# Scatters of token rows issued without waiting for the attention's exponentials

**Profiler page.** The page is one execution under the profiler, slowest core; times in us unless marked ns, Lnnn a source line. Parts: engine busy times, 40 slices in busy tenths (PEclk is TensorE's granted clock), DMA queues, the critical chain, the costliest instruction groups (busy, mean ns, idle before and its releaser), DMA issues. The chain is left out here.

```text
span 2073.7 us, 43415 instructions
## 1 busy us (share of the span) xinstructions
PE 1815.2 (88%) x10080; PEld 1364.0 (66%) x10081; DVE 1146.9 (55%) x3317; ACT 901.8 (43%) x2473; POOL 831.0 (40%) x704
## 2 busy tenths in 40 slices
PE   5703899899999999999989997799999999999969
PEld 5702776767767677676766774577777777777734
DVE  7696766757667576576665752233333333333325
ACT  3320664646646466465564661233333333333311
POOL 0051343323423224233232321466666666666620
PEclk9955999999999999999999998999999999999989
DMA  8874334333333333343332427977776777777769
GB/s 292 315 299 56 97 119 122 107 97 105 113 109 119 99 99 106 102 128 104 94 114 88 141 77 204 279 120 118 115 117 112 114 117 115 117 116 115 117 181 351
DMA packets 191488, 285.74 MB, mean 138 GB/s; under 512 B 30710, under 2 KB 133246, under 8 KB 188130
## 3 DMA queue, kind: packets, MB, share of 16 engines
q0 software_dynamic: 60528, 96.90, 24.8%
q1 hardware_dynamic: 75602, 121.45, 19.1%
q10 hardware_dynamic: 55232, 66.19, 10.7%
HBM read 128.07 MB, written 134.14 MB: 126 GB/s over the span
## 5 line engine op out<-in xcount | busy, mean ns | idle before, releaser
L1257 POOL DMA_INDIRECT sums<-e_y,e_row x288 | 447.2, 1553 | 311.7 <-DVE e_y L1245 141.6
L720 POOL DMA_INDIRECT slot_rows<-m_row,m_idx x256 | 268.4, 1049 | 611.9 <-ACT m_sc L772 504.7
L772 ACT ACTIVATE m_sc<-m_sc,m_low 128x512 f32<-128x512 f32 (+3 forms) x512 | 283.7, 556 | 187.8 <-DVE m_low L902 161.7
L902 DVE CUSTOM_DVE_ANT_0 m_sc<-m_psS,cst 128x512 f32<-128x512 f32 (+3 forms) x512 | 231.1, 487 | 183.4 <-PE m_psS L1055 142.8
L1286 PE MATMUL e_psH<-e_w,e_xt 128*128 x1152 | 324.1, 404 | 0.2
L1286 PE MATMUL e_psY<-e_w,e_ht 128*128 x1152 | 301.7, 385 | 0.0
L1245 DVE TENSOR_SCALAR e_y<-e_psY,e_row 128x256 f32<-128x256 f32 x288 | 139.4, 484 | 242.8 <-PE e_psY L1286 140.3
L1238 DVE TENSOR_SCALAR e_relu<-e_psH 128x256 f32<-128x256 f32 x288 | 122.3, 425 | 222.7 <-PE e_psH L1286 194.7
L1220 ACT ACTIVATE e_xt<-e_psX 128x256 f32<-128x256 f32 x288 | 110.4, 383 | 274.3 <-PE e_psX L1275 191.5
L1072 PE MATMUL m_psT<-cst,m_sc 128*128 128x128 f32 x1280 | 202.8, 280 | 30.1 <-ACT m_pt L783 22.0
L1286 PEld LDWEIGHTS e_psH<-e_w,e_xt 128*128 128x128 f32 x1152 | 196.9, 191 | 40.0 <-issue 1.2
(11 more groups left out here) (178 smaller groups left out, 3083.3 us busy)
## 6 DMA issues: line engine op xcount, KB each, us to landing
e_row<-slot_rows ACTq DMA_DIRECT2D x288, 144.5 KB
m_qs<-m_qhi SPq DMA_DIRECT2D x264, 64.0 KB, 2.0
e_w<-in_w SPq DMA_DIRECT2D x64, 256.0 KB
m_qs<-m_qlo SPq DMA_DIRECT2D x132, 64.0 KB, 2.0
f_xt<-in_x SPq DMA_DIRECT2D x8, 1024.0 KB, 9.1
xnt_hi<-f_hi SPq DMA_DIRECT2D x8, 1024.0 KB, 4.3
xnt_lo<-f_lo SPq DMA_DIRECT2D x8, 1024.0 KB, 7.9
sums<-empty POOLq DMA_DIRECT2D x32, 256.0 KB, 2.9
```

Source lines behind the costliest of these rows:

```text
L720: pool.indirect_dma_start(out=xs, out_offset=bass.IndirectOffsetOnAxis(ap=idx[u][:, k:k + 1], axis=0), in_=row[u][:, :], in_offset=None).t ...
L772: nc.scalar.activation(cols, cols, ACT.Exp, bias=low[:, h % 2, i:i + 1], scale=-1.0, accum_out=total[:, h % 2, i:i + 1]).then_inc(exp_done, 1)
L902: nc.vector.tensor_tensor_reduce(out=sc[:, h % 2, SPC[i]:SPC[i] + n], in0=psS[k % 2][:, 0:n], in1=mask[:, S - n:S], scale=1.0, scalar=3.0e ...
L1257: pool.indirect_dma_start(out=sums[u % 2], out_offset=bass.IndirectOffsetOnAxis(ap=row[u % NR][:, ROW - 1:ROW].bitcast(U32), axis=0), in_= ...
```

**Old kernel.**

- median of 3 runs: 2071.7 us (2064.54 to 2073.66)
- profiled execution: 2075.29 us, span 2073.7 us
- busy over the span: TensorE / VectorE / ScalarE / GpSimd: 88% / 55% / 43% / 40%
- TensorE busy in 120 us, 330 to 450 / 570 to 690 / 930 to 1050 us: 110.88 / 110.85 / 111.93 us
- share of the DMA engines in the same three stretches: 0.35 / 0.36 / 0.33
- first and last scatter of `middle` start: 193.5 and 1229.4 us
- last indirect transfer of the first turn, first scatter of the second: 255.04 and 264.72 us

**Task.**

```python
x = L0_attn_hidden_states                       # (8, 512, 512), float32
xn = _layernorm(x, axis=-1)
x = x + attn(xn) + ffn(xn)

# attn: q = rotary(xn @ w_q.T), k = rotary(...), v: one head of 32 for all 16 query heads
attn = softmax(causal(einsum('bnih,bjh->bnij', q, k)))
out = einsum('bnij,bjd->bind', attn, v) @ w_proj.T + b_proj

# ffn: 8 of 32 experts per token, weights cw
x_lat = x @ fc1_w.T                             # 512 -> 256
h = relu2(einsum('tl,eil->eti', x_lat, w1)) * cw.T[:, :, None]
routed = einsum('eti,eli->tl', h, w2) @ fc2_w.T
shared = relu2(x @ shared_up_w.T) @ shared_down_w.T
return shared + routed
```

**Patch.** The wait ahead of each scatter is taken out. The scatters of a turn then follow one another as GpSimd issues them, once the turn's rows have been loaded. The wait at the end of a turn stays.

```diff
-PACE = B * NH * TB // (G // 2)
...
             with pool.Fori(0, G // 2) as i:
 
-                def pace(n):
-
-                    pool.wait_ge(exp_done, at(i, PACE, 2 * n))
-                    pool.sem_inc(pool_passed, 1)
-
...
                     for k in range(TOPK):
-                        pace(u * TOPK + k)
                         pool.indirect_dma_start(out=xs, out_offset=bass.IndirectOffsetOnAxis(ap=idx[u][:, k:k + 1], axis=0),
                                                 in_=row[u][:, :], in_offset=None).then_inc(sent[u], 16)
```

**Forecast.** TensorE, busy some 110 to 112 of every 120 us, was taken to bound the middle stage; removing GpSimd's off-path wait and moving traffic summed to about 0, giving 2071 us, range 2057 to 2086.

**After the run.** The edit cost 11.2% of the run time.

The kernel became slower: 2300.76 us (median of 10 runs, 2287.67 to 2310.65) against 2068.08 us before (10 runs, 2059.8 to 2081.01), a ratio of 1.1123 with a 95% interval of 1.109 to 1.1155. The profiled execution has a span of 2307.3 us, 233.6 more than the one before.

What follows compares the result with a forecast made beforehand.

Steps and rivals of the forecast that it cites:

- GpSimd's wait is not on the path: Middle stage: GpSimd idles 611.9 us before scatters, 504.7 released by exponentials; ending them sooner removes nothing from the end.
- through at about 720 us: Middle stage: without the wait, a turn takes 33 instead of about 65 us, so scatters finish at about 720 us.
- Both should stay hidden, the sum is about 0: Middle stage: about twice the scatter traffic in the first half, none in the second; a microsecond or two either way.
- two readings: Middle stage: the sixteen DMA engines are only 36% busy, and no wait for them is on TensorE's list.
- The strongest way to be slower: First four batch ends: dense scatters delay next batch's token load and query stacking by 4 us each, giving 2088 us.
- Interference that no wait shows: Middle stage: hidden scatter interference with VectorE or ScalarE, given back by the quiet second half; faster by over 0.5%, chance 0.15.
- TensorE's waits for those copies: Middle stage, 210 to 1230 us: TensorE waits 21.7 us for ScalarE's copy of the turned scores; no named wait is for transfers.

**Why the prediction was wrong.**

The main cause of the measured outcome: indirect transfers that GpSimd issues one behind the other, 1.27 us apart, hold back the signals by which TensorE tells the other engines that a product is done. Between 210 and 690 us the signal that the values of four heads are done came 15.0 us late (median of the seven recorded) where it had come 0.07 us late, and the engines that wait for such signals stood still until the run of 18 indirect transfers was almost or wholly over; the first two batches of attention took 259 and 264 us instead of 127 and 129. With the same scatters 3.2 us apart and no tie to the exponentials the kernel took 2060.01 us against 2300.76.

- **GpSimd's wait is not on the path: right.** The forecast was that ending the scatters earlier gains nothing at the end of the stage. They were through at 688 us instead of 1231, and all that the rest of the stage had from it is the 28.8 us by which six batches without scatters were shorter. The estimate that they would be through at about 720 us, with 33 us for a turn of 16 scatters and two fills, was near: a turn took 31 to 33 us.
- **"Both should stay hidden, the sum is about 0": wrong, and this is the step that failed.** "Both" are the doubled scatter traffic in the first half of the stage and its absence in the second, and their price was put at a microsecond or two at most. The step reasoned from two readings: the DMA engines are only 36% busy, and no transfer stands on TensorE's list of waits. Both were true and told nothing of the price, which was 266.9 us in the first two batches. From 330 to 450 us the DMA share stayed at 0.39 while TensorE did half its work; and with plain transfers of the same rows in the scatters' place the share rose to 0.67 while the kernel took 2034.76 us, faster than before. Transfers of the same rows from the same queue differ in this: plain ones hold TensorE's signals back by 0.04 us at most, indirect ones by up to 19 us.
- **The strongest way to be slower was another one.** The prediction named the token load and the stacking of queries behind dense scatters, 4 us at each of four batch ends, 2088 us. The loss came inside each of the first two batches and was some 14 times as large. Interference that no wait shows was thought of too, with VectorE or ScalarE and as a reason to be faster, if the second half without scatters gives it back. It gave back 28.8 us, but the dense half took nine times as much.
- **What the profile before could have told.** The wait was taken as a matter of volume. But ScalarE's copies of the turned scores had waited 20.1 us for the values' product and 16.9 us for "remote" signals between 200 and 1258 us; with plain transfers these are 9.0 us and none. And TensorE's waits for those copies, 3.4 us at the longest, stood in the prediction as the ordinary price of the chain; with plain transfers they fell from 22.0 us in all to 3.3. They were partly the same effect in small: runs of two to five indirect transfers, signals up to 4.8 us late. Undisturbed batches after the change take 126 to 130 us, where most paced ones took 130 to 134. The waits before (total us, times, longest), and behind them the one with plain transfers:

```profile
PE m_psT L1072 <- ACT m_pt L783: 22.0, 28, 3.4
ACT m_pt L783 <- PE m_psO L1090: 20.1, 9, 2.5
ACT m_pt L783 <- remote: 16.9, 5, 4.5
```

```profile
ACT m_pt L774 <- PE m_psO L1081: 9.0, 8, 1.1
```

- **The clock follows.** The granted clock was 0.69 in the stretch from 330 to 450 us, where TensorE was busy 58.87 of 120 us, and 0.96 from 930 to 1050 us. These are means of stretches at 2.4 GHz (1.00) and at 1.2 GHz (0.50). TensorE was busy 47.5 us more in all (1862.7 against 1815.2), which is part of the loss. It follows from the standstill: with scatters 3.2 us apart or with plain transfers the same stretch has a clock of 1.00 and 0.99, and in the turn whose signals came at 342.62 and 346.90 us it is 1.00 from 322 to 331.5 us and 0.50 from 331.7 to 352, after TensorE had begun to slow down at 328.5.

The Trainium skill, Perfetto Trace Analysis, section Summary: the profiler window per engine type, says that the profile's window of a matmul ends at an estimated end and leaves out the time that its semaphore update takes to spread. This case agrees: a product's row ends at 331.67 us and its signal is recorded at 346.90. The Trainium skill, Trainium Architecture — The Big Picture, section What this means for kernel authors, says that the engines are independent processors; its example is a matmul on TensorE, which doesn't block a copy on VectorE unless a semaphore stands between them. For GpSimd and TensorE the measurement shows otherwise and decides: no instruction of TensorE in this stage waits for a scatter, yet its signals came up to 19.18 us late. VectorE and ScalarE do wait for TensorE's signals, and so they stood still as well, for up to 20.5 and 17.8 us.

What stays open is by which path an indirect transfer reaches TensorE's signals. As the ends of products are modelled, the trace doesn't tell whether the increment alone is held back or the completion of the product with it; TensorE also started products late that had nothing to wait for (up to 1.74 us apart in place of 0.12), so its own work is touched as well as its signals. The runs exclude the bytes (17 KB in place of 148 KB: 2277.78 us), the number of rows (16 in place of 128: 2301.24 us), the average rate over a turn (runs of eight with a turn's traffic as before: 2263.18 us), and GpSimd's busy time (75.26 of 120 us with pauses between the scatters: 2060.01 us). The number of signals that each transfer itself raises was not varied.

**What to carry to other kernels.**

A wait on a side engine may pace something that no list of waits names: before taking it out, look at what the side engine issues in runs, and for short runs that are in the trace already compare the end of a producer's row with the start of its consumer. Where GpSimd issues indirect transfers beside a chain that leans on TensorE's signals, try them some 3 us apart, as here, or use plain transfers where the address allows it. A bare pause on GpSimd did it, and was 0.5% faster here than pacing by ScalarE.

**What the runs showed of the hardware.**

- The cost of indirect transfers to TensorE's signals lies, within what was tried, neither in their bytes nor in their rows: at one every 1.15 to 1.27 us TensorE's signals are late by up to 17 to 19 us, for 148 KB, 17 KB and 16 rows of 132 bytes alike.
- At a distance of 3.2 us almost nothing is left (1.69 us at the longest), and in the `experts` stage, whose 288 indirect additions start 2.4 us apart (median, 1.86 at the least), TensorE's signals are late by 0.02 us at most.
- VectorE's and ScalarE's own signals arrive within 0.01 us throughout, also in the microseconds in which TensorE's stand still (58 records from the fifth transfer of a run on).
- Plain transfers of the same rows from the same queue, 0.6 us apart and at 209 GB/s, delay no signal of TensorE by more than 0.04 us.
